# Depthwise stage: two query chunks as 64x128 matmuls, key parts one by one, another place for a square root

**Trace summary.** How to read it: one execution, slowest core, us unless ns; L and a number is a source line. 1 busy time by engine, 2 the same in 40 slices (tenths; PEclk the granted TensorE clock), 3 DMA queues, 4 the chain that set the end, 5 groups by cost and what they waited for, 6 DMA issues and landing times.

```text
span 1307.5 us, 36488 instructions; the slowest of 8 cores (1292.4 to 1307.5 us)
## 1 busy us (share of the span) xinstructions
PE 1144.1 (88%) x16072; PEld 982.4 (75%) x16072; DVE 822.2 (63%) x1355; ACT 432.8 (33%) x837; POOL 458.4 (35%) x420
## 2 busy tenths in 40 slices
PE   0977999999997999999999997599676999999997
PEld 0643888888886888888888885355376999999996
DVE  6825888986992111112333335955558999999996
ACT  1443676765764000001100001000024555555542
POOL 0335474211100600001000001945236777777751
PEclk9985998986997999999999998799897999999998
DMA  9368678887644000000000000000000000000000
GB/s 250 75 163 186 124 146 155 159 145 131 144 83 179 3 3 3 3 3 3 3 3 2 3 3 2 1 1 0 1 1 1 2 1 2 7 1 1 8 1 7
DMA packets 64246, 65.42 MB, mean 50 GB/s; under 512 B 16513, under 2 KB 59985, under 8 KB 63577
## 3 DMA queue, kind: packets, MB, share of 16 engines
q1 hardware_dynamic: 53417, 56.01, 19.3%
q0 software_dynamic: 3536, 4.06, 2.2%
q10 hardware_dynamic: 7136, 3.02, 1.0%
HBM read 56.43 MB, written 10.69 MB: 51 GB/s over the span
## 4 chain that ended last, share of the span: by engine, by line
PE 70%; DVE 9%; DMA 8%; issue 5%; POOL 4%; SPq 2%; DVEq 1%; ACT 1%; POOLq 0%; ACTq 0%
PE ps L1246 25%; PE ps L1364 14%; PE ps L1282 6%; PE ps L1349 6%; PE ps L1184 4%; DVE pad L1573 4%; DMA pad<-values 3%; PE ps L1171 3%; POOL work L666 2%; PE ps L1112 2%; PE ps L1159 2%; DMA qparts<-work 2%; PE ps L1315 2%; PE ps L1213 1%; DMA XG<-in_x 1%
## 5 line engine op out<-in xcount | busy, mean ns | idle before, releaser
L1246 PE MATMUL ps<-pad,w1T 128*64 128x96 f32 x6840 | 327.0, 249 | 34.0 <-DVE pad L1573 33.9
L1246 PEld LDWEIGHTS ps<-pad,w1T 128*64 128x64 f32 x6840 | 291.3, 137 | 68.8 <-DVE pad L1573 67.0
L1364 PE MATMUL ps<-Fwin,pad 128*128 128x176 f32 x1296 | 220.1, 316 | 10.7 <-issue 5.7
L1573 DVE SCALAR_TENSOR_TENSOR pad<-ps,pad 128x96 f32<-128x96 f32 x190 | 48.9, 258 | 285.1 <-PE ps L1246 285.1
L1364 PEld LDWEIGHTS ps<-Fwin,pad 128*128 128x128 f32 x1296 | 196.2, 192 | 12.6 <-issue 7.1
L750 POOL TENSOR_TENSOR pad<-pad 128x768 f32<-128x768 f32 x108 | 160.7, 1489 | 83.9 <-PE ps L1349 64.7
L666 POOL TENSOR_TENSOR work<-pad 128x392 f32<-128x392 f32 (+1 forms) x52 | 72.5, 1423 | 195.3 <-DVE pad L1449 195.3
L1015 ACT ACTIVATE pad<-ps 128x384 f32<-128x384 f32 x216 | 94.3, 488 | 92.8 <-PE ps L1349 92.5
L1349 PE MATMUL ps<-cst,pad 128*128 128x128 f32 x693 | 98.0, 277 | 11.9 <-POOL pad L750 7.4
L782 ACT ACTIVATE tiny<-tiny 128x1 f32<-128x1 f32 x4 | 0.8, 202 | 321.2 <-DVE tiny L1440 321.2
L1514 DVE TENSOR_REDUCE pad<-ps 128x8 f32<-128x968 f32 x72 | 83.6, 1162 | 36.7 <-PE ps L1159 36.3
(11 more groups left out here) (219 smaller groups left out, 1613.4 us busy)
## 6 DMA issues: line engine op xcount, KB each, us to landing
pad<-qparts SPq DMA_DIRECT2D x72, 192.0 KB, 6.4
pad<-values SPq DMA_DIRECT2D x144, 64.3 KB
qparts<-work SPq DMA_DIRECT2D x12, 576.0 KB, 4.3
XG<-in_x SPq DMA_DIRECT2D x4, 1152.0 KB, 12.5
XG<-in_x SPq DMA_DIRECT2D x12, 384.0 KB, 9.4
work<-in_L_conv_feat_s SPq DMA_DIRECT2D x1, 4096.0 KB
work<-kparts SPq DMA_DIRECT2D x36, 96.0 KB, 4.3
pad<-in_qmask POOLq DMA_DIRECT2D x12, 264.0 KB, 5.4
```

The source lines that it names most:

```text
L1246: m = mm(ps[o, bank, 0:W], w1T[:, t, o], rows[:, src, t:t + W], start=False, stop=(t == 8))
L1364: i = mm(ps[:, 3 * (c % 2) + j // 2, 256 * (j % 2):256 * (j % 2) + WINS * CPG], PTS[(2 * c + j // 3) % 4][0:WK, 128 * (j % 3):128 * (j % 3 ...
L1573: V.scalar_tensor_tensor(out=rw, in0=ps[:, bank, 0:W].unsqueeze(1), scalar=0.0, in1=rw, op0=ALU.max, op1=ALU.add).then_inc(S["row_new"], 1)
```

**Starting point.**

- time, median of 3: 1316.22 us (1306.0 to 1317.72)
- profiled execution: its own time: 1309.59 us
- profiled execution: span of the slowest core: 1307.5 us
- spans of the eight cores: 1292.4 to 1307.5 us
- TensorE busy, share of the span: 1144.1 us, 88%
- VectorE, ScalarE, GpSimd busy: 822.2, 432.8, 458.4 us
- depthwise matmuls (L1112) busy: 68.9 us

**Computes.**

```python
qkv = conv(_gn(x), qkv_w, groups=128)        # depthwise 3x3, 3 outputs for each input channel
q, k, v = split(qkv + qkv_b, 3)              # 128 channels each, 8 heads of 16
logits = einsum('bijnd,bipjqnd->bijnpq', q * 16**-0.5, k_win)   # 8x8 window of keys
out = proj(softmax(logits) @ v_win)
```

**Change tried.** Chunks 6 and 7 of the queries are computed by a new function, query_chunk: nine matmuls of 64x128 with a widened weight in w1T, in which zeros stand where channels do not meet; GpSimd builds it ahead of the key parts (a memset of 64x1152 and two copies). Chunk 7 follows directly on the transposes of the last values, ahead of the early weight transposes. GpSimd does both differences of a key unit before it turns to the next unit, and takes the first queries between units 3, 4 and 5. In ScalarE's order the second rounding of a key unit stands ahead of the query eviction, the square root ahead of key unit 4, and the fourth band behind weight job 2. VectorE computes the square root's argument after its first band in place of its second.

```diff
@@ -387,13 +387,12 @@
-        L0_ORDER = [("band", 0), ("k", 0), ("v", 0), ("q", 0), ("band", 1), ("kr", 0), ("k", 1), ("v", 1), ("q", 1),
-                    ("kr", 1), ("k", 2), ("v", 2), ("q", 2), ("kr", 2), ("load", 2), ("vt", 0),
-                    ("k", 3), ("v", 3), ("q", 3), ("kr", 3), ("vt", 1), ("round", (0, 0)), ("k", 4), ("v", 4), ("q", 4),
-                    ("band", 2), ("kr", 4), ("vt", 2), ("k", 5), ("v", 5), ("q", 5), ("kr", 5),
-                    ("vt", 3), ("round", (0, 1)), ("root", 0), ("load", 3), ("round", (1, 0)), ("vt", 4), ("q", 6), ("vt", 5),
-                    ("round", (1, 1)), ("job", 0), ("job", 1), ("band", 3), ("q", 7), ("job", 2), ("job", 3), ("job", 4),
-                    ("wofs", 0)]
+        L0_ORDER = [("band", 0), ("k", 0), ("v", 0), ("kr", 0), ("q", 0), ("band", 1), ("k", 1), ("v", 1), ("kr", 1),
+                    ("q", 1), ("k", 2), ("v", 2), ("kr", 2), ("q", 2), ("vt", 0), ("load", 2), ("round", (0, 0)),
+                    ("k", 3), ("v", 3), ("kr", 3), ("q", 3), ("vt", 1), ("root", 0), ("k", 4), ("v", 4), ("kr", 4),
+                    ("q", 4), ("round", (0, 1)), ("band", 2), ("vt", 2), ("k", 5), ("v", 5), ("kr", 5), ("q", 5),
+                    ("vt", 3), ("load", 3), ("round", (1, 0)), ("vt", 4), ("q", 6), ("round", (1, 1)), ("vt", 5),
+                    ("q", 7), ("job", 0), ("job", 1), ("job", 2), ("band", 3), ("job", 3), ("job", 4), ("wofs", 0)]
         LATE_TAPS = [(3, t, HB * half) for t in range(1, TAPS) for half in range(2)]
@@ -561,19 +560,20 @@
-            for i in range(6 + 1):
-                if i < 6:
-                    g.wait_ge(S["k_ev"], i + 1)
-                    x = kf[i % 2]
-                    nc.gpsimd.tensor_tensor(x, x, kpart[i % 2][0], ALU.subtract).then_inc(S["k_rest"], 1)
-                if i >= 1:
-
-                    g.wait_ge(S["k_round"], i)
-                    p = kpart[(i - 1) % 2]
-                    nc.gpsimd.tensor_tensor(p[2], kf[(i - 1) % 2], p[1], ALU.subtract).then_inc(S["k_split"], 1)
-
-
+            nc.gpsimd.memset(w1T[0:2 * QUAD], 0.0)
             g.drain()
+            nc.gpsimd.tensor_copy(w1T[0:QUAD, :, 0:3 * QUAD], qkvT[0:QUAD])
+            nc.gpsimd.tensor_copy(w1T[QUAD:2 * QUAD, :, 3 * QUAD:C], qkvT[QUAD:2 * QUAD, :, 0:QUAD]
+                                  ).then_inc(S["qw_ready"], 1)
+            g.drain()
+
+            def key_parts(i):
+
+                g.wait_ge(S["k_ev"], i + 1)
+                x, p = kf[i % 2], kpart[i % 2]
+                nc.gpsimd.tensor_tensor(x, x, p[0], ALU.subtract).then_inc(S["k_rest"], 1)
+                g.wait_ge(S["k_round"], i + 1)
+                nc.gpsimd.tensor_tensor(p[2], x, p[1], ALU.subtract).then_inc(S["k_split"], 1)
             def query_parts(tr):
                 return ([Qsp[tr % 2][:, j].rearrange("p (u a b) -> p u a b", a=8, b=8) for j in range(3)],
@@ -590,12 +590,19 @@
                 g.dma_start(Qst[tr % 2][STACK:KDIM], m.unsqueeze(1).broadcast_to([KR + KC, HEADS, ROWQ])
                             ).then_inc(S[f"qm_in{tr % 2}"], 16)
-            for tr in range(2):
-                query_rest(tr, 0)
-                query_rest(tr, 1)
-
-                g.wait_ge(S["kv_ps"], Q_FREE[tr])
-                load_masks(tr)
+            for i in range(4):
+                key_parts(i)
+            query_rest(0, 0)
+            key_parts(4)
+            query_rest(0, 1)
+
+            g.wait_ge(S["kv_ps"], Q_FREE[0])
+            load_masks(0)
+            key_parts(5)
+            query_rest(1, 0)
+            query_rest(1, 1)
+            g.wait_ge(S["kv_ps"], Q_FREE[1])
+            load_masks(1)
             def late_tap(k):
                 b, t, lo = LATE_TAPS[k]
@@ -1090,7 +1097,7 @@
             def depthwise(u, q):
-                if u is not None and u >= 2:
+                if u >= 2:
                     pe.wait_ge(S["k_ev"], u - 1)
                     pe.wait_ge(S["v_ev"], u - 1)
                 if q >= 2:
@@ -1104,11 +1111,9 @@
                             if layer == 0:
                                 r = BAND * Q_BANDS + ROWS * q + a
                                 src, bank = padm[lanes, r:r + ROWS, b:b + W], 2 + q % 2
-                            elif u is not None:
+                            else:
                                 r = 16 * u + a
                                 src, bank = padm[lanes, r:r + 15:2, b:b + 95:2], 2 + 2 * layer + u % 2
-                            else:
-                                continue
                             m = mm(ps[o:o + QUAD, bank, 0:384], qkvT[lanes, t, QUAD * j:QUAD * j + QUAD], src,
                                    start=(t == 0), stop=(t == TAPS - 1))
                             if t == TAPS - 1:
@@ -1117,6 +1122,15 @@
                                 if (g, j) == (3, 2):
                                     m.then_inc(S["kv_ps"], 1)
+            def query_chunk(q):
+
+                pe.wait_ge(S["qc_ev"], q - 1)
+                for t in range(TAPS):
+                    r = BAND * Q_BANDS + ROWS * q + t // 3
+                    i = mm(ps[:, 2 + q % 2, 0:384], w1T[0:2 * QUAD, t, :],
+                           padm[0:2 * QUAD, r:r + ROWS, t % 3:t % 3 + W], start=(t == 0), stop=(t == TAPS - 1))
+                i.then_inc(S["qc_ps"], 1)
+
             def transpose_early(job):
                 if job == 0:
                     pe.wait_ge(S["w_in"], W_IN)
@@ -1131,11 +1145,12 @@
                 if u >= 2:
                     transpose_values(u - 2)
             transpose_values(4)
-            depthwise(None, 6)
+            pe.wait_ge(S["qw_ready"], 1)
+            query_chunk(6)
             transpose_values(5)
+            query_chunk(7)
             transpose_early(0)
             transpose_early(1)
-            depthwise(None, 7)
             for job in range(2, EARLY):
                 transpose_early(job)
@@ -1490,10 +1505,10 @@
                         v.drain()
                     i = tap(b, t)
                 i.then_inc(S["q_ready"], 1)
-                if b == 1:
-
+                if b == 0:
                     v.wait_ge(S["w_in"], W_IN)
                     V.tensor_scalar(lv, rvar, EPS, None, ALU.add).then_inc(S["l1c_var"], 1)
+                if b == 1:
                     v.wait_ge(S["l1c_sd"], 1)
                     V.reciprocal(lrs, lsd)
                     v.drain()
```

More of the change, by code:

```diff
@@ L309, in build_program @@
         gn_stats gn_mean gn_var gn_sd gn_apply gn_dve_apply l1c_var l1c_sd
-        qkvw_ready wt_ps wt_ev wprep fs_scaled f_cut l1diag
+        qkvw_ready qw_ready wt_ps wt_ev wprep fs_scaled f_cut l1diag
         band_zero band_in0 band_in1 q_scaled gq_ps band_ready q_ready kv_ps k_ev v_ev qc_ps qc_ev
```

**Forecast.** The prediction took the transfer chain, with TensorE's preparation 4 us behind, to bound the start of the scores. Weighting 12 us at 0.6 and 6 us at 0.4 gave near 10 us off 1316: 1307 us, between 1297 and 1315.

**Outcome.** The kernel now needs 0.83% more time.

The changed kernel takes 1325.54 us (median of 20 runs) where the kernel before takes 1312.92 us (median of 20 in the same rounds): a ratio of 1.0083, 95% interval 1.0059 to 1.0108. It is slower by about 11 us. (The ratio leaves disturbed runs out, the medians do not.)

A forecast was written before the change was run, and what follows sets the result against it.

The forecast's parts named there:

- The rest of the kernel keeps its time: Everything outside the preparation ahead of the scores, attention included: no change in time was forecast.
- The one that ends last is the transfer chain: Ahead of the scores: key and query writes and reads end last, at 126.6 us, TensorE's preparation 4 us earlier.
- the 10 to 14 us that were said for the queries' reads: Ahead of the scores: key-by-key splitting lands these reads 10 to 14 us earlier, near 114 us, less loaded-DMA losses.
- TensorE ready near 119 us even at the low clock: TensorE's preparation: if wider tiles do not keep the clock high, smaller gaps alone give 119 us, gain 6 us.
- the sum: Whole kernel: 0.6 x 12 plus 0.4 x 6, near 10 us off 1316.
- The high clock for the wider matmuls, given 6 in 10: Two lone query chunks: each falls from 11.7 to about 6 us, TensorE ready near 110 us; chance 6 in 10.
- The way to slower that was named: Key units: GpSimd and ScalarE waits hold back key evictions, stalling TensorE some 6 us: 1322 us; over 1% slower 0.04.

**Why the prediction was wrong.**

The forecast was 1307 us, 9 us below 1316; it became about 11 us more than the kernel before (ratio 1.0083).

Two edits that do no work show it from both sides. With 215 idle instructions at the start of the changed kernel the attention took 266.9 us; with 41 at the start of the kernel before, which puts its boundaries where the change has them, it took 279.1 us and the kernel was slower by a ratio of 1.0052 (1.0013 to 1.0092). By these timed runs the moved boundaries are worth some 7 of the 11 us (2 to 12); the later scores, below, fit the rest. The Trainium skill ("Runtime: NRT & Kernel Launch", Instruction fetch mechanics) has blocks of 16 KiB, 256 instructions, fetched over a DMA queue of the sequencer's own, and calls the cost of a crossing "mostly hidden". Period and size agree with this trace; hidden it isn't where the DMA is full, with stalls of up to 4.7 us in the changed kernel. That the packet waits behind the transfers in the DMA engines is inferred: it starts late (0.2 to 2.0 us into the first stall, where before it was mostly ahead of it), and in the depthwise stage, whose boundaries did not move, the stalls grew from 1.5 to 4.1 us on the median core as the DMA share rose from 0.52 to 0.65. No run took the competing transfers away.

**"The rest of the kernel keeps its time"** is therefore the step that failed worst: by means over the cores the attention has 12.2 of the 14.9 us between the two profiled executions.

**"The one that ends last is the transfer chain"** (the keys' and queries' parts, written to DRAM and read back) held on the slowest core of the profiled execution before, and hardly elsewhere. There the queries' reads ended 4 us behind TensorE. On six of the eight cores the scores began within 0.6 us of TensorE's own last preparation; the median was 120.6 us, not 126.9. The chain also gained far less than the 10 to 14 us that were said for the queries' reads: on the median core they landed 1.4 us earlier, at 118.7 us. Key unit 4 was written 7.2 us earlier, as said, but unit 5 only 0.4 us where 6 were said; TensorE itself finished that unit 4.5 us later. The queries' write came 6.0 us earlier and then took 7.5 us to land instead of 4.4, at a DMA share of about 1.0 where it had been 0.86. And it was worth nothing where TensorE was last.

**TensorE ready near 119 us even at the low clock** (for a gain that the sum took as 6 us; 126.6 less 119 are 7.6) was wrong by 6: it was ready at 124.9 us, 4.7 later than before. The step left out what the new order puts behind the second chunk. From that chunk's end to the last preparation matmul 10.1 us pass instead of 4.9: two weight transposes that used to stand ahead of the chunk now follow it, about 1.5 us each, and the fourth band of queries stands between two weight evictions on ScalarE, which makes TensorE wait 2.9 us. With the band put ahead of the last eviction the scores began at 122.8 us. The gaps in front of the two chunks did shrink, by some 5 us together, but that was eaten by a depthwise stage whose six units ended 4.5 us later than before: it began 1.4 us later (32.8 against 31.4 us), and the code stalls in it took 2.6 us more. No run took these two apart.

**The high clock for the wider matmuls, given 6 in 10, did not come.** The wide chunk took 11.9 us at a granted clock of 0.50, the narrow one 11.7. The half of this step that held is that at one clock the 64x128 matmul gains nothing over four 32x32 ones side by side. In the changed kernel the clock had fallen 2 to 3 us ahead of the first chunk, while TensorE waited for ScalarE, and it rose in neither form. In the Trainium skill ("TensorE: Matmul & The Clock Gate", The HAM clock gate) the default state is the throttled one and activity releases it; here neither form released it in 11.8 us of unbroken matmuls.

**The way to slower that was named** gave 1322 us, by key evictions that are held back and stall TensorE by some 6 us. The time landed near it by luck, as the way was another: in the units of the depthwise stage TensorE waited 1.3 us for ScalarE's evictions on the slowest core.

Added up by means over the cores: 5.1 us ahead of the scores and 12.2 us in the attention, less 2.4 us behind it; the timed runs, of many executions, show 11 us. With both costs taken out, the code shifted back and the fourth band early, the changed kernel took 1323.22 us against 1336.31 us unaltered on the same chip, and a ratio of 1.0027 (0.9997 to 1.0057) to the kernel before: even so the change brings nothing that can be measured.

**What to carry to other kernels.**

Before pricing a change from one profiled core, look at when the stage begins on all of them: the slowest core's last chain may be that core's alone. In a long unrolled program, a change of the instruction count moves every fetch boundary behind it; where idle "issue" time stands inside a group of equal instructions and the DMA engines are full, compare a version with idle instructions added at the start before blaming or praising the change itself. When work is moved ahead of other work, write down the new serial order of what now stands behind it, to the last item.

**What the runs showed of the hardware.**

- A TensorE stall of 4.4 us for code was followed by 17.1 us at a granted clock of 0.50: 175 matmuls in 17.1 us, the next 180 in 9.9 us. By an estimate from these rows the low clock cost some 7 us more.
- On one chip the shifted kernel before had its transfers last ahead of the scores on the median core (scores at 124.8 us, preparation done at 119.4); on another the kernel before had not (120.6 and 120.2). Which chain is last there differs between executions or chips.
- Code stalls stand at the same instruction on every core. In the eight executions the attention had 19 to 24 stalls over 0.8 us inside groups of matmuls, on eight cores together, at the one alignment and 32 to 36 at the other, each ending 1.2 to 1.9 us after a packet of 16,384 bytes had landed.
- At unmoved boundaries the code stalls of the depthwise stage grew from 1.5 to 4.1 us on the median core when earlier transfers raised the DMA share between 31 and 82 us from 0.52 to 0.65.
- Two waits on reached semaphores, one behind the other, go into one TensorE instruction: 430 waits added 215 instructions, and the first depthwise matmul began at 33.0 us on the median core, against 32.8 without them.
